# Operand stacks of the sixteen small heads: 75 rows against 128 rows, with new merge lists

## The chip, the cores and the metric

The kernel runs on one core of one Trainium2 chip. The metric is the device time of one execution in microseconds (us), from the first instruction to the last. The core's engines run side by side, each through its own list of instructions in order: TensorE (PE, matrix products; its weight loads are shown apart as PEld), VectorE (DVE), ScalarE (ACT), GpSimd (POOL), and SyncE (SP), which here only issues DMAs (data transfers). They wait for each other by semaphores. TensorE's clock is granted at one of two levels, 1.2 and 2.4 GHz; the profile gives the mean granted share as PEclk (0.50 is 1.2 GHz, 1.00 is 2.4 GHz).

## The reference

The input is 32 sequences of 256 tokens with 128 features. Each passes two blocks of the kind x + gate * f(layernorm(x) * (1 + scale) + shift), with the modulation computed once from a small condition vector:

```
x = x + ga * attnA(h)      # A: 8 heads of 64, causal, 256 x 256 scores
x = x + gb * ffnB(h)       # B: two layers (B0, B1) of windowed attention, 8 heads of 64,
                           #    each followed by a gated feed-forward (gelu, 341 wide)
x = x + ga * attnC(h)      # C: 16 heads of 8, all 256 x 256 scores, rotary positions
x = x + gb * ffnD(h)       # D: feed-forward with 4-bit quantised values, 352 wide

# attnC
scores = einsum('blhd,bshd->bhls', q, k) / sqrt(8)
out    = einsum('bhls,bshd->blhd', softmax(scores), v) @ W_o.T
```

## The kernel before

**Two lanes.** The 32 sequences are worked in 16 rounds of two. Each of the two sequences of a round is a lane (0 and 1), with its own buffers, its own four banks of PSUM and its own semaphores. A lane's work is a fixed list of steps: the phases ahead of A and core A, the phases and core of B0, of B1 and of C, then D. The program has a start section, a hardware loop of 15 rounds and an end section. Lane 1 is one stage behind lane 0: at the loop's edge lane 0 ends its core B0 and lane 1 its core A.

**Merge lists.** Each engine works both lanes' lists in one order. `TURNS` holds this order for every engine and section as run lengths: so many steps of lane 0, then so many of lane 1, and so on (`in_turns`). A step is the same on all engines (`("core", "C", "max", 3)`, `("C.stack", 0)`), and an engine that has nothing to do in it skips it. An engine waits in order: when the next instruction of one lane isn't ready, the other lane's behind it waits too. Nothing else sets the order.

**Core C.** The scores of the small heads must be exact, so each query and key value is split into three bf16 parts (`C.split`; GpSimd for the queries, VectorE for the keys) and the nine products of parts are summed in one bf16 matmul by stacking them along the contraction. A head has 8 features, so 9 * 8 = 72 rows, and 3 more rows carry the negated maximum of each query (in three parts) against rows of ones: 75 rows (`CSTACK`). The stack of a lane is the tile `k_heads`, seen as bf16. It is filled by DMA: `C.split` writes `parts` (named probs in the profile), six DMAs copy them to the memory `bounce` (L667), four read them back as 72 rows (L675), in two groups of eight heads; one DMA writes the three rows of zeros (queries) and ones (keys) (L661, `in_c_rows`); and `core_step` on SP writes the negated maxima (L685). The feed-forward of B1 and the quantisation of D use the same tile `k_heads` for other data (`gelu`, `hid`, `ff_n`), so the stack can be filled only when B1 has read its last row.

For a head, step `max` makes the 256 x 256 scores in two matmuls (L792) and VectorE takes their row maxima (L1213); step `rows` turns eight heads' maxima round (L800) and sends them to the stack; step `weights` makes the transposed scores less the maximum (L809) for ScalarE's exponential; step `values` multiplies the weights with v (L823). `max` of the first eight heads waits for `s_stack[0]`, which counts three DMAs (the constant rows and the first group), and `weights` of the first head waits for `s_rows[0]`.

Of the kernel before, what the change touches and what calls it, by code (L numbers as in the profile page):

```python
# [26 lines left out]
CSTACK = CROWS + 9 * CDH  # L27
# [143 lines left out]
BEFORE_C = (out_phases("B1") + geglu_phases(1) + [("x_of_B",)] + norm_phases(4)  # L171
# [71 lines left out]
def in_turns(turns, steps):  # L243

    at = [0, 0]
    for n, run in enumerate(turns.split()):
        L = n % LANES
        for i, step in steps[L][at[L]:at[L] + int(run)]:
# [9 lines left out]
        "start": (  # L258
            "0 1 1 1 1 1 1 1 2 1 2 1 2 1 4 3 1 3 2 1 2 1 2 1 2 1 4 1 5 2 1 1 1 2 1 2 3 1 1 2 3 1 2 1 17 1 1 2 6 1 "
            "2"  # L260
        ),
        "loop": "60 66 6 25 24 2 44 4 15 6 2 9 6 46 48 47",
        "end": (
# [7 lines left out]
        "start": "0 1 1 1 2 1 1 4 1 2 2 1 1 3 1 3 9 3 3 1 3 1 1 2 3 2 4 1 1 1 1 1 1 1 3 2 11 1 9 1 9 1 2",  # L271
        "loop": (
# [5 lines left out]
        ),  # L278
        "end": (
# [7 lines left out]
        "start": "2 4 1 1 2 1 1 1 1 2 1 1 2 2 1 2 1 1 6 4 4 1 3 1 1 2 3 2 3 1 4 3 5 1 4 1 8 1 9 1 5 1 2",  # L287
        "loop": (
# [4 lines left out]
        ),  # L293
        "end": (
# [4 lines left out]
        ),  # L299
    },  # L300
    "vector": {
        "start": "0 1 2 2 2 5 1 2 3 2 3 1 6 1 2 1 1 1 1 1 1 4 1 1 2 1 1 1 2 1 5 1 1 2 1 1 4 1 2 1 15 1 2 1 9 1 2",
        "loop": (
# [1258 lines left out]
```

## Time and profile before

| | |
|---|---|
| runs | 4683.96 us median of 3 (4673.24 to 4689.88) |
| profiled execution | 4683.94 us; span in the trace 4682.1 us |
| PE busy | 3766.3 us, 80% |
| PE weight loads | 2213.4 us, 47% |
| DVE busy | 2934.0 us, 63% |
| ACT busy | 2448.2 us, 52% |
| POOL busy | 834.8 us, 18% |
| granted TensorE clock, mean | 0.89 of full speed |
| DMA | 100.15 MB, queue of SP 7.0% of the sixteen DMA engines' time |

Busy time is the time in which an engine has at least one instruction under way; one divided by the span says how near the engine is to being the bound of the whole, though not of a stage. The chain of work that ended last holds only the last fraction of a per cent, so the reading goes by stages of one round of the loop instead: the trace repeats one pattern, and two rounds in a row took 287 and 286 us (1009 to 1296 and 1296 to 1582), with PE busy for 236.2 and 235.1 us of them.

### The profile page before, as it was taken

The numbers are of one execution on the slowest core, as the hardware profiler recorded it, in microseconds if no ns is written. First come the engines' busy times: TensorE is split into PE (matmuls) and PEld (weight loads), VectorE is DVE, ScalarE is ACT, GpSimd is POOL, SyncE is SP. The second block draws the span as 40 slices with busy tenths as digits, with TensorE's granted clock in tenths as the row PEclk, the third lists the DMA queues.
The fourth block names the chain that finished last, engine by engine and source line by source line (L and its number), as shares of the span: only waits on it lengthen the run. The fifth ranks groups of instructions, "written<-read, shape, count | busy, mean of one in ns | idle before, by whom it ended". The sixth has DMA issues, their size and how long they took to land. (4 is left out here: it accounts for less than half of the span.)

```text
span 4682.1 us, 82305 instructions
## 1 busy us (share of the span) xinstructions
PE 3766.3 (80%) x20833; PEld 2213.4 (47%) x20833; DVE 2934.0 (63%) x8376; ACT 2448.2 (52%) x7044; POOL 834.8 (18%) x968
## 2 busy tenths in 40 slices
PE   4788888888878878888787888888788887887876
PEld 3444444445444444444454454454444444444543
DVE  3666666565665666666656666666666666666665
ACT  2545546455554645546455464555545555464553
POOL 0212212021120211202112021211202112021120
PEclk9889989898898989989899898988989989898987
DMA  2010000101001010000100001000010100001001
GB/s 72 1 44 5 23 25 2 45 4 33 15 5 42 4 43 5 22 24 4 44 5 22 26 2 44 5 23 25 2 45 4 44 5 22 24 4 44 3 14 32
DMA packets 120031, 100.15 MB, mean 21 GB/s; under 512 B 13730, under 2 KB 109324, under 8 KB 119436
## 3 DMA queue, kind: packets, MB, share of 16 engines
q1 hardware_dynamic: 119532, 94.26, 7.0%
q8 instruction: 220, 3.60, 0.3%
q14 instruction: 279, 2.29, 0.2%
HBM read 51.50 MB, written 41.94 MB: 20 GB/s over the span
## 5 line engine op out<-in xcount | busy, mean ns | idle before, releaser
L1048 ACT ACTIVATE probs<-banks,negmax 128x128 f32<-128x128 f32 (+1 forms) x1536 | 626.0, 428 | 334.3 <-DVE negmax L1237 333.0
L1062 ACT ACTIVATE probsT<-banks 128x384 f32<-128x384 f32 (+1 forms) x1056 | 506.5, 526 | 438.3 <-PE banks L856 237.3
L754 POOL TENSOR_TENSOR probsT<-rz,one_col 128x256 f32<-128x256 f32 x384 | 233.8, 614 | 1902.6 <-DVE rz L1243 1902.6
L1236 DVE TENSOR_REDUCE negmax<-banks 128x1 f32<-128x128 f32 x768 | 218.7, 285 | 501.1 <-PE banks L844 496.6
L856 PE MATMUL banks<-ident,probs 128*128 128x128 f32 x2304 | 366.6, 295 | 167.7 <-DVE qk_sin L1247 115.3
L717 POOL TENSOR_TENSOR qk_cos<-qk_cos,qk_sin 128x512 f32<-128x512 f32 x256 | 324.9, 1269 | 933.3 <-DVE qk_sin L1344 933.3
L892 PE MATMUL banks<-wqkv_b,shifted 128*128 128x512 f32 x768 | 409.8, 650 | 64.8 <-DVE shifted L1325 61.8
L1213 DVE TENSOR_REDUCE neg_c<-banks 128x2 f32<-128x512 f32 x512 | 339.1, 684 | 110.1 <-PE banks L792 103.3
L856 PEld LDWEIGHTS banks<-ident,probs 128*128 128x128 f32 x2304 | 267.1, 148 | 279.9 <-issue 177.3
L844 PE MATMUL banks<-kT,qT 64*128 64x128 f32 (+1 forms) x3072 | 380.8, 369 | 0.0
L869 PE MATMUL banks<-probsT,v_ab 128*64 128x256 f32 (+1 forms) x3072 | 360.0, 358 | 0.0
L1048 ACT ACTIVATION_READ_ACCUMULATOR probs<-banks,negmax 128x1 f32 x1536 | 328.2, 214 | 0.0
L1247 DVE TENSOR_TENSOR qk_sin<-banks,hT 128x256 f32<-128x256 f32 x384 | 162.2, 422 | 265.0 <-ACT hT L1062 174.8
L1237 DVE TENSOR_REDUCE negmax<-banks 128x1 f32<-128x256 f32 x768 | 318.5, 415 | 0.0
L792 PE MATMUL banks<-k_heads 75*128 75x256 bf16 x1024 | 253.4, 352 | 79.5 <-DVE neg_c L1213 45.3
L844 PEld LDWEIGHTS banks<-kT,qT 64*128 64x128 f32 x3072 | 214.6, 197 | 132.8 <-issue 132.8
L886 PE MATMUL banks<-ident,probsT 128*128 128x128 f32 x896 | 192.9, 304 | 103.2 <-ACT probsT L1062 57.6
L869 PEld LDWEIGHTS banks<-probsT,v_ab 128*64 128x64 f32 x3072 | 196.7, 143 | 133.5 <-issue 83.0
L1098 ACT ACTIVATE k_heads<-banks 128x512 f32<-128x512 f32 x256 | 152.7, 596 | 195.7 <-PE banks L892 139.4
L1072 ACT ACTIVATE rstd<-mean_var,eps_col 128x2 f32<-128x2 f32 x192 | 56.6, 295 | 376.4 <-DVE mean_var L1273 374.1
L892 PEld LDWEIGHTS banks<-wqkv_b,shifted 128*128 128x128 f32 x768 | 141.8, 203 | 195.4 <-issue 105.2
L839 PE MATMUL banks<-mask_bf,ident_bf 128*128 128x384 bf16 x768 | 201.0, 346 | 20.9 <-ACT kT L1062 16.9
(172 smaller groups left out, 7075.3 us busy)
## 6 DMA issues: line engine op xcount, KB each, us to landing
bounce<-probs SPq DMA_DIRECT2D x192, 192.0 KB, 2.8
k_heads<-bounce SPq DMA_DIRECT2D x128, 288.0 KB
x_in<-in_x SPq DMA_DIRECT2D x32, 128.0 KB, 2.1
out_x<-x_out SPq DMA_DIRECT2D x32, 128.0 KB, 1.9
wqkv_b<-in_wqkv_b SPq DMA_DIRECT2D x1, 1536.0 KB
k_heads<-in_c_rows SPq DMA_DIRECT2D x32, 48.0 KB
k_heads<-neg_rows SPq DMA_DIRECT2D x64, 12.0 KB
wqkv_a<-in_wqkv_a SPq DMA_DIRECT2D x1, 768.0 KB
```

What stands on the lines that cost most here:

```text
L717: g.tensor_tensor(qk_cos[L][:, u, :], qk_cos[L][:, u, :], qk_sin[L][:, u % 2, :], ALU.add).then_inc(s_rotsum[L], 1)
L754: g.tensor_tensor(spread_rz(L).rearrange("p t (a d) -> p t a d", d=DH), both, one_col[:].unsqueeze(2).unsqueeze(3).broadcast_to([P, NT, 2, ...
L792: last = mm(ps(L, name)[:, t * T:(t + 1) * T], q[:, h, t * P:(t + 1) * P], k[:, h, :], start=True, stop=True)
L844: last = mm(ps(L, f"S{p}.{a}")[:, cols], qT[L][rows, c, t * P:(t + 1) * P], kT[L][rows, c, 0:(t + 1) * P], start=False, stop=True, tile_po ...
L856: last = tp(ps(L, name)[:, n * P:(n + 1) * P], pair_probs[L][:, 2 * (p % 2) + a, n * P:(n + 1) * P], ident[:])
L869: last = mm(acc[DH * a:DH * (a + 1), s * P:T], v_ab[L][:, s, 2 * c + a, :], probsT[L][:, a, s * T:s * T + T - s * P], start=(s == 0), stop ...
L892: mm(ps(L, name)[:, 0:w.shape[-1]], src[:, t * P:(t + 1) * P], w, start=True, stop=True).then_inc(sem_filled(L, name), 1)
L1048: last = f(pair_probs[L][:, b, cols], ps(L, f"S{p}.{a}")[:, cols], ACT.Exp, bias=negmax[L][:, b, t:t + 1], accum_out=z[L][:, b, t:t + 1])
L1062: f(dst, src, func).then_inc(sem_taken(L, name), 1)
L1213: v.tensor_reduce(neg_c[L][:, C_ORDER[n], :], ps(L, name).rearrange("p (t n) -> p t n", t=NT), AX_X, ALU.max, negate=True).then_inc(sem_ta ...
L1236: v.tensor_reduce(negmax[L][:, b, 0:1], both[:, a, 0:P], AX_X, ALU.max, negate=True)
L1237: v.tensor_reduce(negmax[L][:, b, 1:2], both[:, a, P:3 * P], AX_X, ALU.max, negate=True).then_inc(s_max[L], 1)
```

## The change

Three things are changed.

1. The order of rows in the stack: the 72 rows of parts come first and the 3 rows of maxima behind them. Rows 75 to 127 are filled with zeros, and every matmul of `max` and `weights` takes all 128 rows.
2. The constant rows (3 of zeros or ones and 53 of zeros, 56 rows of 16 KB) are still one DMA for each sequence. It is a step of its own, `C.rows`, that stands ahead of the layernorm before C and waits until B1's feed-forward is taken out of its bank; before, it was the first part of step `C.stack`.
3. All `TURNS` lists are replaced by others.

```
-CSTACK = CROWS + 9 * CDH
+C_DATA = 9 * CDH
+CSTACK = C_DATA + CROWS
...
-BEFORE_C = (out_phases("B1") + geglu_phases(1) + [("x_of_B",)] + norm_phases(4)
+BEFORE_C = (out_phases("B1") + geglu_phases(1) + [("x_of_B",), ("C.rows",)] + norm_phases(4)
...
     "sync": {
-        "loop": "60 66 6 25 24 2 44 4 15 6 2 9 6 46 48 47",
+        "loop": "0 22 61 19 6 2 10 14 13 6 60 31 8 93 48 19",
...
+            elif phase == "C.rows":
+                sp.wait_ge(*is_taken(L, i, "B1.y"))
+                sp.dma_start(k_heads[L][C_DATA:P].rearrange("p a n -> p (a n)"), a["c_rows"]).then_inc(s_stack[0][L], 16)
             elif phase == "C.stack":
                 sp.wait_ge(s_ksplit[L], 5 * i + 1)
                 n, = args
-                if n == 0:
-                    sp.wait_ge(s_ksplit[L], 5 * i + 1)
-                    sp.dma_start(k_heads[L][0:CROWS].rearrange("p a n -> p (a n)"), a["c_rows"]).then_inc(
-                        s_stack[0][L], 16)
...
-                    sp.dma_start(stacks[L][CROWS:CSTACK, w, heads, :], bounce[L][w].rearrange(
+                    sp.dma_start(stacks[L][0:C_DATA, w, heads, :], bounce[L][w].rearrange(
...
-                sp.dma_start(stacks[L][0:CROWS, 0, CGROUP * n:CGROUP * (n + 1), :], neg_rows[L][:, n, :]).then_inc(
+                sp.dma_start(stacks[L][C_DATA:CSTACK, 0, CGROUP * n:CGROUP * (n + 1), :], neg_rows[L][:, n, :]).then_inc(
...
-            q, k = stacks[L][0:CSTACK, 0], stacks[L][0:CSTACK, 1]
+            q, k = stacks[L][:, 0], stacks[L][:, 1]
...
-    ones = np.full((CROWS, CHEADS * T // 2), 0x3F803F80, np.uint32).view(f)
-    c["c_rows"] = np.concatenate([np.zeros_like(ones), ones], 1)
+    rows = np.zeros((P - C_DATA, 2, CHEADS * T // 2), np.uint32)
+    rows[:CROWS, 1] = 0x3F803F80
+    c["c_rows"] = rows.view(f).reshape(P - C_DATA, CHEADS * T)
```

In the orders below, a name ends in the number of its lane. Line numbers of the changed kernel are lower by 5 on the compute engines (L787 is the L792 of before, L804 the L809, L851 the L856).

**TensorE, where lane 0's first maxima (L792, on k_heads_0) stand among lane 1's attention of B1 (L856 turns its weights, L869 multiplies them with v).** Before:

```order
L886 MATMUL banks1_1<-ident,probsT_1 128x128 x2
L869 MATMUL banks1_1<-probsT_1,v_ab_1 64x256 x2
L869 MATMUL banks1_1<-probsT_1,v_ab_1 64x128 x2
...
L856 MATMUL banks1_1<-ident,probs_1 128x128 x3
...
L839 MATMUL banks1_0<-mask_bf,ident_bf 128x384 x2
L844 MATMUL banks1_0<-kT_1,qT_1 128x128 x2
L844 MATMUL banks1_0<-kT_1,qT_1 128x256 x2
...
L792 MATMUL banks0_0<-k_heads_0 128x256 x2
```

And in the changed kernel:

```order
L881 MATMUL banks1_1<-ident,probsT_1 128x128 x2
L864 MATMUL banks1_1<-probsT_1,v_ab_1 64x256 x2
L864 MATMUL banks1_1<-probsT_1,v_ab_1 64x128 x2
...
L787 MATMUL banks0_0<-k_heads_0 128x256 x2
...
L851 MATMUL banks1_1<-ident,probs_1 128x128 x3
...
L834 MATMUL banks1_0<-mask_bf,ident_bf 128x384 x2
```

The first maxima of lane 0 (four heads, of which one row is shown) moved ahead of lane 1's third turn and fourth scores. Lane 0's projection for C (L899 on w_c) also moved, ahead of lane 1's first scores of B1.

**VectorE, where lane 0's last maxima (L1213) meet lane 1's gated feed-forward (L1382).** Before:

```order
L1289 TENSOR_SCALAR normed_1<-banks1_1,mean_var_1,rstd_1 128x128 x2
...
L1213 TENSOR_REDUCE neg_c_0<-banks0_0 128x2
...
L1382 SCALAR_TENSOR_TENSOR k_heads_1<-banks1_1,b1a,k_heads_1 128x256 x2
...
L1382 SCALAR_TENSOR_TENSOR k_heads_1<-banks1_1,b1a,k_heads_1 85x256
...
L1213 TENSOR_REDUCE neg_c_0<-banks0_0 128x2
...
L1222 CAST neg_parts_0<-neg_c_0 128x16
```

And in the changed kernel:

```order
L1284 TENSOR_SCALAR normed_1<-banks1_1,mean_var_1,rstd_1 128x128 x2
...
L1208 TENSOR_REDUCE neg_c_0<-banks0_0 128x2
...
L1217 CAST neg_parts_0<-neg_c_0 128x16
...
L1377 SCALAR_TENSOR_TENSOR k_heads_1<-banks1_1,b1a,k_heads_1 128x256 x2
...
L1377 SCALAR_TENSOR_TENSOR k_heads_1<-banks1_1,b1a,k_heads_1 85x256
```

All sixteen maxima of lane 0 and the parts of the second eight now stand ahead of lane 1's feed-forward; before, the last of them stood behind it.

**TensorE, where lane 1's projection for C (L899 on hT_1 and w_c) stands among lane 0's last weights (L809) and values (L823).** Before:

```order
L823 MATMUL banks0_1<-probs_0,v_c_0 32x256 x4
...
L899 MATMUL banks1_0<-hT_1,w_c 128x256 x2
...
L809 MATMUL banks0_0<-k_heads_0 128x256 x2
...
L809 MATMUL banks0_1<-k_heads_0 128x256 x2
...
L823 MATMUL banks0_1<-probsT_0,v_c_0 32x256 x4
...
L978 MATMUL banks1_1<-w_c,hT_1 128x128 x2
```

And in the changed kernel:

```order
L818 MATMUL banks0_1<-probsT_0,v_c_0 32x256 x4
...
L804 MATMUL banks0_0<-k_heads_0 128x256 x2
...
L894 MATMUL banks1_0<-hT_1,w_c 128x256 x2
...
L818 MATMUL banks0_1<-probs_0,v_c_0 32x256 x4
...
L973 MATMUL banks1_1<-w_c,hT_1 128x128 x2
```

Lane 1's projection moved back by three heads' weights and one pair's values of lane 0: before it stood ahead of weights 10, now it stands behind weights 12. Not shown: lane 1's first eight maxima now stand in one piece, with lane 0's last two small transposes ahead of D (L886 on normed_0 and hT_0) behind them; before, these stood between the first, third and fourth of them.

## Rows read from the trace of the kernel before

**Rows 1.** One round by stages: stretch, length, busy time (count) of each engine, clock, DMA.

```profile
1048.00:1096.00 48.00, 41.55 (x263) 26.95 (x264) 28.81 (x93) 31.94 (x101) 10.11 (x12) 1.00 0.01 2
1096.00:1131.00 35.00, 25.99 (x125) 16.78 (x124) 18.94 (x54) 15.71 (x50) 8.96 (x12) 0.71 0.25 70
...
1170.00:1196.00 26.00, 19.55 (x67) 8.46 (x67) 18.23 (x55) 9.01 (x19) 0.19 (x1) 0.54 0.17 47
```

**Rows 2.** What TensorE waited for, whole span: total, times, longest.

```profile
PE banks L792 <- DMA k_heads<-bounce: 31.9, 15, 2.8
```

**Rows 3.** Lane 1's maxima and other stretches at the low clock.

```profile
1184.00:1188.00 4.00, 3.70 (x17) 1.51 (x16) 3.66 (x14) 0.69 (x2) 0.00 (x0) 0.50 0.03 7
1188.00:1191.00 3.00, 2.60 (x12) 1.36 (x12) 2.89 (x10) 1.97 (x5) 0.00 (x0) 0.50 0.00 0
...
1104.00:1108.00 4.00, 4.00 (x18) 3.29 (x17) 2.62 (x11) 2.63 (x6) 0.00 (x0) 0.50 0.00 0
...
1225.00:1229.00 4.00, 4.00 (x22) 2.77 (x20) 3.15 (x11) 1.88 (x7) 0.63 (x1) 0.57 0.02 4
```

**Rows 4.** TensorE in order of time: start, length, what; lane 0's D products.

```profile
1191.17 2.71 PE L892 MATMUL banks<-wg_q,qk_sin 128*128 128x352 f32 x4
...
1194.77 1.35 PE L892 MATMUL banks<-wu_q,qk_sin 128*128 128x352 f32 x4
```

**Rows 5.** Weight loads of bf16 operands with 75 and with 128 rows.

```profile
L792 PEld LDWEIGHTS banks<-k_heads 75*128 75x128 bf16 x1024 | 85.2, 112 | 209.9 <-DVE neg_c L1213 137.9 <-issue 62.5
...
L839 PEld LDWEIGHTS banks<-mask_bf,ident_bf 128*128 128x128 bf16 x768 | 70.6, 102 | 71.1 <-ACT kT L1062 34.5 <-issue 23.4 <-ACT x_out L1062 6.6
```

**Rows 6.** SP's DMA issues in one round: start, time of issuing, what.

```profile
1121.54 1.56 SPq L675 DMA_DIRECT2D k_heads<-bounce  x4
1139.75 15.13 SPq L685 DMA_DIRECT2D k_heads<-neg_rows  x2
...
1163.76 0.27 SPq L661 DMA_DIRECT2D k_heads<-in_c_rows  x1
1164.16 3.85 SPq L667 DMA_DIRECT2D bounce<-probs  x6
1170.12 1.56 SPq L675 DMA_DIRECT2D k_heads<-bounce  x4
```

**Rows 7.** When B1's feed-forward is taken, lane 0 and lane 1 (VectorE).

```profile
1101.46 0.48 DVE L1389 SCALAR_TENSOR_TENSOR yT<-banks,b,yT 128x256 f32<-128x256 f32 x1 [0.79 <-PE banks L968]
...
1153.48 0.48 DVE L1389 SCALAR_TENSOR_TENSOR yT<-banks,b,yT 128x256 f32<-128x256 f32 x1
```

**Rows 8.** DMA rates: stretches in which the bounce and the read back run.

```profile
1118.00:1120.00 2.00, 1.27 (x10) 0.78 (x10) 0.94 (x4) 1.56 (x8) 0.59 (x1) 0.88 1.01 291
...
1174.00:1176.00 2.00, 0.61 (x2) 0.13 (x2) 1.25 (x9) 0.50 (x2) 0.00 (x0) 0.50 0.78 223
```

**Rows 9.** TensorE around lane 0's and lane 1's first maxima.

```profile
1125.43 1.29 PE L869 MATMUL banks<-probsT,v_ab 128*64 128x256 f32 x8
1128.25 0.87 PE L856 MATMUL banks<-ident,probs 128*128 128x128 f32 x6 [1.52 <-DVE qk_sin L1247]
...
1130.24 0.61 PE L792 MATMUL banks<-k_heads 75*128 75x256 bf16 x4
...
1175.37 0.61 PE L792 MATMUL banks<-k_heads 75*128 75x256 bf16 x2 [1.82 <-DMA k_heads<-bounce]
```

**Rows 10.** The gate product at either clock, and a maximum that waited behind it.

```profile
1025.36 1.56 PE L899 MATMUL banks<-hT,w 128*128 128x256 f32 x6
...
1145.94 2.92 PE L899 MATMUL banks<-hT,w 128*128 128x256 f32 x6
...
1149.33 0.69 DVE L1213 TENSOR_REDUCE neg_c<-banks 128x2 f32<-128x512 f32 x1 [2.93 <-PE banks L792]
```

**Rows 11.** Lane 0's last pairs of weights: the values of one pair.

```profile
1162.38 1.06 PE L823 MATMUL banks<-probsT,v_c 128*32 128x256 f32 x8
...
1163.91 1.06 PE L823 MATMUL banks<-probs,v_c 128*32 128x256 f32 x8
```

More of the change, by code:

```diff
@@ L257 @@
     "sync": {
[L258 to L261, printed above, removed]
-        "loop": "60 66 6 25 24 2 44 4 15 6 2 9 6 46 48 47",
+        "start": "1 1 4 3 1 1 4 1 8 3 3 1 2 1 2 2 1 1 1 1 3 3 3 2 5 1 1 1 2 1 1 1 1 3 2 1 2 1 1 1 7 1 2 1 9 2 3",
+        "loop": "0 22 61 19 6 2 10 14 13 6 60 31 8 93 48 19",
         "end": (
[4 rows of a table removed]
[4 rows of a table added]
         ),
@@ L270 @@
     "tensor": {
-        "start": "0 1 1 1 2 1 1 4 1 2 2 1 1 3 1 3 9 3 3 1 3 1 1 2 3 2 4 1 1 1 1 1 1 1 3 2 11 1 9 1 9 1 2",
+        "start": "0 2 1 1 3 2 1 2 1 4 1 3 3 1 1 1 5 2 3 1 3 6 1 1 6 3 2 1 1 1 2 1 1 1 1 1 33",
         "loop": (
[5 rows of a table removed]
[4 rows of a table added]
         ),
         "end": (
[4 rows of a table removed]
[4 rows of a table added]
         ),
@@ L286 @@
     "scalar": {
-        "start": "2 4 1 1 2 1 1 1 1 2 1 1 2 2 1 2 1 1 6 4 4 1 3 1 1 2 3 2 3 1 4 3 5 1 4 1 8 1 9 1 5 1 2",
+        "start": "0 4 5 1 1 2 1 1 2 2 1 4 3 5 1 1 4 2 3 1 1 2 1 1 6 3 1 1 6 1 1 2 5 1 27",
         "loop": (
[4 rows of a table removed]
[4 rows of a table added]
         ),
         "end": (
[4 rows of a table removed]
[4 rows of a table added]
         ),
@@ L301 @@
     "vector": {
-        "start": "0 1 2 2 2 5 1 2 3 2 3 1 6 1 2 1 1 1 1 1 1 4 1 1 2 1 1 1 2 1 5 1 1 2 1 1 4 1 2 1 15 1 2 1 9 1 2",
+        "start": "0 1 1 2 1 3 6 2 3 3 3 4 1 2 2 2 1 2 1 1 2 2 1 1 3 2 5 3 3 1 1 2 22 1 13",
         "loop": (
[4 rows of a table removed]
[4 rows of a table added]
         ),
         "end": (
[4 rows of a table removed]
[4 rows of a table added]
         ),
@@ L316 @@
     "gpsimd": {
-        "start": "2 1 3 1 2 1 3 2 4 1 1 2 1 4 2 2 3 2 3 1 2 1 1 2 1 1 2 4 3 1 5 1 2 1 5 2 7 1 5 1 10 1 1 1 1",
+        "start": "3 1 1 1 4 2 1 3 4 1 1 1 1 4 2 2 1 6 3 1 2 2 4 3 2 1 1 2 2 1 3 2 15 1 19",
         "loop": (
-            "6 11 1 1 4 4 1 2 2 1 1 3 4 3 9 4 3 2 3 3 23 23 3 10 25 2 16 3 12 1 11 30 35 1 3 26 3 27 3 16 10 4 1 "
-            "4 2 10 1 4 3 1 4 2 5 1 3 2 3 2 3 1 2 1"
+            "0 8 11 4 1 2 1 5 1 2 1 2 1 2 8 3 3 3 7 2 3 1 19 16 4 7 61 10 1 5 3 26 35 34 3 4 3 9 11 16 9 1 9 7 3 "
+            "9 3 21 3 6 2 1"
         ),
         "end": (
[4 rows of a table removed]
[3 rows of a table added]
         ),
```

64 rows, old and new, of the table TURNS are left out of this document.

## The prediction, made before the changed kernel was run

> **What bounds the kernel now.** I read the page's busy shares first. TensorE is busy for 80% of the span and no other engine for over 63%, yet it idles for 4682.1 - 3766.3 = 916 us, so it is not a bound that holds everywhere. The reader is to see next that the work repeats: two rounds of 287 and 286 us have the same busy times, and the loop has 15 rounds. So I read one round by stages [rows 1]. In the middle of lane 0's and lane 1's attention (1048 to 1096) PE is busy for 41.55 of 48 us at the full clock: there it is the bound. From 1096 to 1131 it is busy for 26.0 of 35 us at 0.71 of the clock: lane 0 waits for its operand stack of C, lane 1's attention of B1 runs alone, and its chain of short steps (scores, maximum, exponential, turn, values) leaves gaps on every engine. From 1170 to 1196, with lane 1's maxima and lane 0's quantisation, DVE is busy for 18.2 of 26 us and the clock is 0.54. The waits of PE give the size of the one that hangs on the stack's DMAs: 31.9 us in 15 waits, so 2.1 us a round [rows 2]. A gain in the small heads is thus a gain of latency or of clock in two stages of some 30 us each, and not of PE's work.
>
> **The padding.** It adds no instruction to a compute engine and no column to a matmul. Loading weights of 128 rows costs what loading those of 75 costs: 102 against 112 ns in the mean [rows 5]. So by itself it adds 0 us, and the question is what the clock does. In 1184 to 1191, nearly all of PE's time is matmuls with 75 rows; PE is busy for 3.70 of 4 and 2.60 of 3 us, and the clock stays at 1.2 GHz. In 1225 to 1229 PE is busy for 4.00 of 4 us, all with 128 rows, and the clock comes back within the stretch (0.57 in the mean). But in 1104 to 1108 it is also busy for 4.00 of 4 us with 128 rows, and stays at 0.50 [rows 3]. So the trace allows, but doesn't force, that 75 rows count for less than 128.
>
> If they do, the clock of lane 1's stage comes back some microseconds earlier. What is that worth? Up to 1191 nothing: DVE is busy for 3.66 of 4 and 2.89 of 3 us there [rows 3], and PE waits for it. At 1191.17 lane 0's four gate products take 2.71 us, where four of the same shape take 1.35 us once the clock is back at 1194.77 [rows 4]. That is 1.36 us a round, and it stands in front of ScalarE's silu and lane 0's D. Bounds: 0, if the rows don't count, and -(3.70 + 2.60 + 2.71) / 2 = -4.5 us a round, if DVE were no bound. I take half of 1.36, -0.7 us a round, since the two readings are about even for me.
>
> [...]
>
> **The constant rows.** Before, their DMA is issued ahead of the first bounce and takes SP 0.27 us, with the bounce following 0.40 us after it (1163.76, 1164.16) [rows 6]. This chain ends in the wait of [rows 2], so its going is worth between 0 and -0.4 us a round; the bounce waits for GpSimd's parts as well, so I take -0.2. The new DMA moves 56 * 16 KB = 896 KB in place of 48 KB. At the 291 and 223 GB/s of [rows 8] that is 3.2 to 4.1 us, for each sequence. Is it covered? Lane 0's can start when B1's feed-forward is taken, at 1101.46 + 0.48 = 1101.9, and its first maximum is at 1130.24: 28 us. Lane 1's can start at 1153.96 [rows 7], but on SP's queue it stands behind lane 0's second row of maxima, issued at 1139.75 + 15.13 = 1154.9. It is over by 1159 to 1160, with the load of the next input behind it, and lane 1's first bounce starts at 1164.16: some 4 us are left. Nothing else of SP is due between. So I cost it at 0; without that cover it would be 4 us a round in lane 1. Behind C.rows on SP stand only the same lane's input load and stack; the order of SP's queue otherwise stays as it was.
>
> **The lists.** Of the places where the orders differ, three bear on a stage that waits.
>
> First, lane 0's maxima in front of lane 1's third turn. Lane 1's chain shows what the stack's DMAs take: four issues from 1170.12, and the first maximum, which waited for them for 1.82 us, starts at 1175.37, 5.25 us later [rows 6, 9]. Lane 0's are issued from 1121.54, so its first eight heads are ready at 1126.8. But its first maximum starts at 1130.24, because lane 1's third turn (which waited 1.52 us) and fourth scores stand before it [rows 9]. Lane 1's second values end at 1125.43 + 1.29 = 1126.7, so in the new order the first maximum finds its stack ready, and starts 3.4 us earlier. The projection is also further ahead in the order, so the stack should be no later. Lane 1's third turn, ready at 1128.25, then waits for four heads, until 1129.5 to 1130. Net between 0 and -3.4 us a round; I take -2.0, the earlier start less most of lane 1's delay.
>
> Second, all of lane 0's maxima in front of lane 1's feed-forward. Now VectorE waits 2.93 us for a maximum whose matmul stands behind a gate product of 2.92 us at 1.2 GHz; the same six take 1.56 us at 2.4 GHz [rows 10]. In the new order no maximum stands behind it, and this stall goes. What is late next is lane 1's gate itself, which is behind one more maximum and may still run at the low clock. Between 0 and -2.9 us a round; I take half, -1.5.
>
> Third, lane 1's projection for C stands behind three more heads' weights and a pair's values. A pair takes 1163.91 - 1162.38 = 1.53 us [rows 11], so three heads are 2.3 us. Everything of lane 1's stack is that much later, against lane 0's core, and the wait of 2.1 us before its first maximum grows by up to 2.3 us. Part of it is filled by DVE's and ACT's work for lane 0. Between 0 and +2.3 us; I take +1.5. In the other stages of the round the orders swap neighbours, with nothing that I can put a sign to: 0, within 1 us to either side. The start and end sections have lists of their own; there I take 0, within 10 us.
>
> **The sum.** A round: -0.7 - 0.2 - 2.0 - 1.5 + 1.5 = -2.9 us. Times 15 rounds: -43.5 us. The profiled execution took 4683.94 us, and the median of the runs is 4683.96, so nothing is to be carried over: 4683.9 - 43.5 = 4640 us.
>
> **The rivals.**
>
> The gains come together (4575 us). Padding gives the full 1.4, the first place 3.4, the second 2.9, the constant rows 0.4, and the third costs 0.8: -7.3 us a round, -109 us. For it speaks that each end is read from a row, and that a stage at 0.54 and one at 0.71 of the clock have the most to give; against it, that what one lane gains is waited for by the other at the loop's edge.
>
> The clock goes by busy time alone, and padding does nothing (4651 us). The sum without the first term is -2.2 us a round, -33 us. For it speaks the stretch at 1104, against it the one at 1184 [rows 3].
>
> No change that can be told (4684 us). The first two places shift slack that isn't on the path: DVE was waiting for lane 1 in both, and lane 0 waits later, for lane 1's C. Then -0.9 of padding and rows stands against +0.9 of the third place.
>
> Slower (4735 us). Lane 1's stack is the path. Its projection is 2.3 us later, and the eight maxima of lane 1 in one piece push lane 0's last transposes ahead of D behind three to five more maxima of some 0.7 us each, so lane 0's quantisation is 2.1 us later; the first two places give 1 us together. That is +3.4 us a round, +51 us. It decides from the point where lane 0's D, and not lane 1's C, is what the next round's core A waits for. Against it speaks that PE is free for 6 of 26 us in this stage [rows 1].
>
> **How the numbers follow.** The forecast of 4640 has 0.32, the large gain 0.17, the clock by busy time alone 0.15, no change 0.16, slower 0.20. About 0.3% of 4684, 14 us, is what a measurement of this kernel can tell from no change. The forecast, the large gain and the second rival are on the faster side: 0.64. No change has 0.16 and slower 0.20. The range must take in cases of both signs: it goes from 4572, just under the large gain, to 4712, which leaves out about half of the slower case and a little of the large gain. The forecast's own range is 4605 to 4670.
>
> **What would show it.** Right: L787 and L804 in place of L792 and L809 take as long as before at each clock; the constant rows are issued before lane 0's and lane 1's projection and no maximum waits for them; lane 0's first maximum starts within 1 us of lane 1's second values; no wait near 2.9 us of a maximum for its matmul; the wait for the stack grows from 2.1 to 3 or 4 us a round; the mean clock rises from 0.89 by 0.01. Wrong: a first maximum of lane 0 that waits for its stack's DMAs; a clock that stays at 1.2 GHz up to the gate products of D, which would take the first term away; a round longer than 287 us; or a stack's DMA that meets the 896 KB.

## The result, and the profile after

The changed kernel takes 4814.01 us (median of 4 runs, 4807.89 to 4825.88) against 4686.26 us of the kernel before in the same comparison (4673.24 to 4689.88). The ratio is 1.0281, with a 95% interval of 1.0253 to 1.0309: 128 us slower. I had forecast 4640 us, faster, and a range up to 4712. Both are wrong.

The profiled execution took 4825.88 us, the longest of the four. These lines of its page answer to the table of before: span, busy time of each engine with its share and count of instructions, the TensorE clock in 40 slices, and the DMA total.

```profile
span 4824.1 us, 82305 instructions
PE 3745.0 (78%) x20833; PEld 2214.6 (46%) x20833; DVE 2958.7 (61%) x8376; ACT 2457.6 (51%) x7044; POOL 838.8 (17%) x968
PEclk9889989899898988989899998998989989898887
DMA packets 122079, 127.94 MB, mean 27 GB/s; under 512 B 14082, under 2 KB 109676, under 8 KB 119788
```

TensorE does the same number of instructions in 21 us less (3745.0 against 3766.3), at a mean clock of 0.896 in place of 0.890. So its idle time grew from 916 to 1079 us. The whole loss, and more, is waiting.

The stages that answer to [rows 1], each moved by the 40 us that this kernel is behind at that point:

```profile
1088.00:1136.00 48.00, 40.77 (x268) 26.38 (x268) 27.84 (x92) 33.29 (x105) 9.98 (x13) 1.00 0.01 2
1136.00:1171.00 35.00, 22.36 (x122) 14.79 (x121) 22.42 (x59) 15.25 (x47) 10.18 (x13) 0.86 0.38 98
1210.00:1236.00 26.00, 18.10 (x63) 8.01 (x62) 18.42 (x53) 6.14 (x14) 0.19 (x1) 0.54 0.20 61
```

In the second and third stretch PE is busy for less (22.36 in place of 25.99 us, 18.10 in place of 19.55), at 0.86 and 0.54 of the clock, where it was 0.71 and 0.54. A matmul of `max` takes 348 ns in the mean (352 before) and one of `weights` 291 (301). In the list of waits (what waited for what: us in total, times, longest) these answer to [rows 2] and to a wait that had been small:

```profile
PE banks L787 <- DMA k_heads<-bounce: 85.5, 32, 4.3
PE banks L881 <- POOL qk_cos L722: 137.9, 76, 6.0
```

The wait for the stack is now 2.7 us in the mean and stands in both lanes, where it was 2.1 in lane 1 alone. TensorE's wait for GpSimd's rotated queries and keys was 8.0 us in 23 times. The worst case of the loop stands in each round (4.65 or 4.66 us each time):

```profile
1303.57 1.11 PE L881 MATMUL banks<-ident,qk_cos 128*128 128x128 f32 x4 [4.66 <-POOL qk_cos L722]
```

To place the loss I measured milestones in every trace: how long after lane 0's first bounce DMA of the round a certain product starts, as a mean over 13 rounds of the loop. C.out is the product behind core C (on w_c), D gate the one on wg_q, "A ends" and "B0 ends" the output products of the cores (on wo_a, wo_b). "Old order" is explained below.

| us behind lane 0's bounce | before | after | old order |
|---|---|---|---|
| lane 0: C.out | 55.6 | 56.1 | 56.2 |
| lane 1: C.out | 102.5 | 108.7 | 101.6 |
| lane 1: D gate | 118.1 | 126.1 | 116.1 |
| lane 0: A ends | 129.5 | 124.2 | 129.0 |
| lane 1: A ends | 183.5 | 188.2 | 182.7 |
| lane 0: B0 ends | 187.4 | 192.5 | 187.4 |
| later of B1 of lane 0, B0 of lane 1 | 252.1 | 259.1 | 252.4 |
| next bounce (the round) | 285.4 | 294.2 | 285.1 |

A round is 8.8 us longer. Up to lane 0's C.out, which holds all three places that I had weighed in core C, the two kernels are even. Then lane 1's way from C to D gets 6 to 8 us late while lane 0's A ends 5 us early, and 4.7 to 5.1 us remain once both have passed. Another 3.7 us come behind B0. The start section is later too: the first bounce is at 278.3 in place of 256.1 us.

### The profile page after: what moved, and what is told of

Same layout as the page of the kernel before. It is cut to its first block and busy times, and to the rows that moved or that the text cites. A ratio compares the mean times of both kernels' runs of the same rounds, so it can differ in the third digit from the quotient of the medians.

```text
span 4824.1 us, 82305 instructions
## 1 busy us (share of the span) xinstructions
PE 3745.0 (78%) x20833; PEld 2214.6 (46%) x20833; DVE 2958.7 (61%) x8376; ACT 2457.6 (51%) x7044; POOL 838.8 (17%) x968
## 5 line engine op out<-in xcount | busy, mean ns | idle before, releaser
L851 PE MATMUL banks<-ident,probs 128*128 128x128 f32 x2304 | 353.0, 289 | 158.8 <-DVE qk_sin L1242 100.8
L887 PE MATMUL banks<-wqkv_b,shifted 128*128 128x512 f32 x768 | 402.7, 652 | 55.0 <-DVE shifted L1320 47.8
L851 PEld LDWEIGHTS banks<-ident,probs 128*128 128x128 f32 x2304 | 255.6, 144 | 275.1 <-issue 165.3
L787 PE MATMUL banks<-k_heads 128*128 128x256 bf16 x1024 | 243.6, 348 | 155.7 <-DMA k_heads<-bounce 85.5
L864 PE MATMUL banks<-probsT,v_ab 128*64 128x256 f32 (+1 forms) x3072 | 339.9, 343 | 0.0
L881 PE MATMUL banks<-ident,qk_cos 128*128 128x128 f32 x1024 | 205.5, 365 | 153.3 <-POOL qk_cos L722 137.9
L881 PEld LDWEIGHTS banks<-ident,qk_cos 128*128 128x128 f32 x1024 | 164.7, 189 | 204.0 <-issue 184.3
L887 PEld LDWEIGHTS banks<-wqkv_b,shifted 128*128 128x128 f32 x768 | 147.9, 204 | 208.1 <-issue 119.9
L881 PE MATMUL banks<-ident,probsT 128*128 128x128 f32 x896 | 187.6, 300 | 69.7 <-ACT probsT L1057 57.7
```

The lines of the kernel that those rows point to most:

```text
L787: last = mm(ps(L, name)[:, t * T:(t + 1) * T], q[:, h, t * P:(t + 1) * P], k[:, h, :], start=True, stop=True)
L851: last = tp(ps(L, name)[:, n * P:(n + 1) * P], pair_probs[L][:, 2 * (p % 2) + a, n * P:(n + 1) * P], ident[:])
L864: last = mm(acc[DH * a:DH * (a + 1), s * P:T], v_ab[L][:, s, 2 * c + a, :], probsT[L][:, a, s * T:s * T + T - s * P], start=(s == 0), stop ...
L881: last = tp(ps(L, name)[0:rows, col:col + P], src, ident[:])
L887: mm(ps(L, name)[:, 0:w.shape[-1]], src[:, t * P:(t + 1) * P], w, start=True, stop=True).then_inc(sem_filled(L, name), 1)
```

## The experiments

All were timed against the kernel before on the same chip; I give the difference of the two medians. The ratios come from all runs and not from the medians, so the two can part by a few microseconds. "Old order" means the merge order of the kernel before on every engine, with the step `C.rows` put in ahead of `C.qk`; all kernels have 128 rows unless said. The length of the lists moves the line numbers: L848, L754, L854 here are the L881, L787, L887 of the changed kernel.

**1. Order or padding?** Four kernels:

```
 e1_old_order:  128 rows, C.rows;  TURNS: the old order
 e1_rows75:     TURNS: the new order
-            q, k = stacks[L][:, 0], stacks[L][:, 1]
+            q, k = stacks[L][0:CSTACK, 0], stacks[L][0:CSTACK, 1]
-                sp.dma_start(k_heads[L][C_DATA:P]...
+                sp.dma_start(k_heads[L][C_DATA:CSTACK]...
 e1_tail_C:     start, end, and loop up to lane 0's C.tok and lane 1's C.split: new; behind it old
 e1_tail_B0:    start, end, and loop up to lane 0's qk 0 of B0 and lane 1's A.qk 2: new; behind it old
```

> The changed kernel (128 rows, constant rows as a step of their own) with the merge order of the kernel before on every engine. Theory A (the loss of 128 us is the order of the loop's second half): 4670 to 4690 us, no slower than the kernel before. Theory B (the 128 rows or the 896 KB of constant rows cost the time): 4800 to 4815 us, as the changed kernel. Theory C (both share): in between, 4720 to 4770.

> The changed kernel with its new order, but 75 rows in each matmul of the small heads and only the 3 constant rows sent (48 KB). Theory A: 4805 to 4820 us, as the changed kernel, and 5 to 10 more if the 128 rows had given clock back. Theory B: 4680 to 4690. The difference to the changed kernel is what padding and the 896 KB are worth together under this order.

> The changed kernel, but in the loop the steps from lane 0's token step behind C and lane 1's split of C to the loop's end stand in the order of the kernel before, on every engine. Start and end sections and the first half of the round (which holds the two places that I had expected to gain 3.5 us a round, and the one to lose 1.5) keep the new order. Theory A: the round goes from 294 back to 285 or 286 us, 4690 to 4705 us in all, where the rest over 4684 is the start and end sections (10 us each by the trace). Theory C (the loss is spread over the whole round): 4740 to 4780.

> As the run before, but only the last part of the loop is in the old order: from lane 0's first queries of B0 and lane 1's third A projection on. It holds the place where TensorE waited 4.66 us for GpSimd's rotated keys with nothing of lane 1 beside it, since lane 1's attention of A stood behind lane 0's turns of B0. Theory A in its narrow form (this one place): 4690 to 4710 us, as the run with the larger piece. If other places of the second half carry it: 4740 to 4800 us.

| | us | less before | ratio, 95% interval |
|---|---|---|---|
| e1_old_order | 4679.45 | -5.5 | 0.9978 (0.9959 to 0.9996) |
| e1_rows75 | 4857.99 | +173.1 | 1.0378 (1.0351 to 1.0405) |
| e1_tail_C | 4749.54 | +64.6 | 1.0130 (1.0107 to 1.0152) |
| e1_tail_B0 | 4814.10 | +129.2 | 1.0270 (1.0237 to 1.0303) |

The order costs everything, and the padding nothing: theory B fell. But theory A was too simple. The second half of the round gives back only half. And its last part gives nothing, though it holds the wait of 4.66 us shown above. In `e1_tail_B0` that wait is gone (the waits of this kind fall from 137.9 to 61.8 us in all) and lane 1's output leaves at 149.2 us behind the bounce in place of 159.7, but its A still ends at 188.1 us. Taking away the longest wait in the list alone gave nothing.

**2. One part of the loop at a time.** The old order, with the new one in a single part:

```
 loop of every engine, cut at steps of lane 0 / lane 1
 part B:  from the loop's start to C.qk / first scores of B1
 part C:  from there to C.tok / C.split
 part A:  from there to qk 0 of B0 / A.qk 2
 ends:    the start and end sections
```

> The old order everywhere (with 128 rows; 4679 us measured), and the new one only in the loop between lane 0's token step behind C and its first queries of the next B0. There lane 0's attention A stands ahead of lane 1's token step, output and quantisation. Theory D (lane 1's way from C through D to its A is the path, and the new order makes it 6 to 8 us later, of which 4 to 5 stay): about 289 us a round in place of 285.1, 4735 to 4745 us; lane 1's output product of C at 108 us behind lane 0's bounce, in place of 101.6. Rival (what costs is the wait for GpSimd's rotated keys, which stands behind this stretch): 4675 to 4690.

> The old order everywhere, and the new one only from the loop's start to lane 0's projection of C. There all four query and key products and a value product of lane 0's B1 stand ahead of lane 1's turns of B0. Theory E (lane 1's turns and first scores come later, TensorE waits alone for GpSimd, and lane 0's core B1 ends some 3.5 us later): +3.5 to +4 us a round, 4730 to 4740 us. Rival (the second half of the round does it all): 4675 to 4690.

> The old order everywhere, and the new one only from lane 0's projection of C to the end of its core C. These are the three places of my prediction by themselves. The prediction's theory: -2.0 - 1.5 + 1.5 = -2 us a round against the old order, about 4650 us. Theory F (the first maxima only wait for the stack's DMAs in place of standing behind lane 1, 2.7 us twice a round): 0 to +0.5 us a round, 4680 to 4690 us.

> The old order in the loop, the new one in the start and the end section alone. My prediction took 0 for them, within 10 us. By the traces the first bounce of lane 0 is 17 to 22 us later under the new order, and the end 4 us longer: 4695 to 4705 us. If the first round of the loop takes that up: 4680 to 4690.

Measured: A +61.0 us (ratio 1.0130, 1.0113 to 1.0147); B +166.6 (1.0355, 1.0330 to 1.0379); C +45.3 (1.0104, 1.0085 to 1.0122); ends +83.2 (1.0167, 1.0143 to 1.0192). That couldn't be: the ends alone cost 83 us, with a round of 290.7 us, though the loop was meant to be the old one. The trace showed why. At the seam behind part A, the lists of the three kernels B, C and ends had one more difference: lane 1's steps from its third A product to its last quantisation step stood behind lane 0's first layernorm of B0. On TensorE these are lane 1's last two A products and its values, on VectorE the last five quantisation steps of lane 1. TensorE, old order and then `e2_new_ends`, at the same place of a round (start, length, what; in brackets the wait before it):

```profile
1532.47 1.13 PE L861 MATMUL banks<-hT,wqkv_a 128*128 128x256 f32 x4
1533.44 1.89 PE L914 MATMUL banks<-qk_sin,wo_a 128*128 128x256 f32 x8
...
1539.50 0.43 PE L848 MATMUL banks<-ident,normed 128*128 128x128 f32 x2 [1.36 <-DVE normed L1251]
1540.31 0.87 PE L848 MATMUL banks<-ident,ff_h 128*128 128x128 f32 x6 [0.38 <-DVE ff_h L538]
```

```profile
1573.29 1.99 PE L919 MATMUL banks<-qk_sin,wo_a 128*128 128x256 f32 x8 [0.61 <-DVE qk_sin L1214]
...
1579.26 0.68 PE L853 MATMUL banks<-ident,normed 128*128 128x128 f32 x2 [2.88 <-DVE normed L1256]
1579.73 3.62 PE L866 MATMUL banks<-hT,wqkv_a 128*128 128x256 f32 x8
...
1587.42 0.87 PE L853 MATMUL banks<-ident,ff_h 128*128 128x128 f32 x6 [1.57 <-DVE ff_h L543]
```

The products on `hT,wqkv_a` of lane 1 had filled the time ahead of lane 0's layernorm. Moved behind it, they leave a wait of 2.88 us and are then done alone, and TensorE waits once more, for VectorE's last quantisation of lane 1 (ff_h), which now also stands behind the layernorm.

The changed kernel has the same placement, and has it for all of lane 1's A products and values:

```profile
1288.10 0.43 PE L881 MATMUL banks<-ident,normed 128*128 128x128 f32 x2 [2.03 <-DVE normed L1284]
1288.38 1.95 PE L894 MATMUL banks<-hT,wqkv_a 128*128 128x256 f32 x8
```

So it is a part of the new order, and not only of the seam. `e1_tail_B0` and `e2_new_A` have it too, by their lists. That the first of these gained nothing therefore says nothing of this placement.

**3. The same without the seam**, and the padding alone under the old order:

> As the run of the loop's first part in the new order, but without its second difference: there lane 1's last two A products and its values also stood behind lane 0's first layernorm of B0. Theory G (that seam alone costs 4.5 to 5.5 us a round, since VectorE then does lane 1's second quantisation behind lane 0's work): 75 us less, 4775 to 4790 us, which leaves the new order of this part 6 us a round of its own. If the seam costs nothing: 4856 again.

> As the run of core C's part in the new order, without the same seam. This is what my prediction's three places do alone. The prediction's theory gives -2.0 - 1.5 + 1.5 = -2.0 us a round against the old order: 4650 us. In the run with the seam, lane 0's output left 1.4 us earlier behind its bounce than in the old order, before the seam: 4679 - 15 * 1.4 = 4658. If the places shift only slack (lane 0 then waits for lane 1 later): 4679.

> The old order in the whole loop, word for word, and the new one in the start and end sections, without the seam. Theory G: 4773 - 75 = 4698 us, so 15 to 20 us for the two sections, where my prediction took 0 within 10. If the seam costs nothing: 4773.

> The old order with 75 rows and the constant rows (3, not 56) as a step of their own. It parts the padding from the early constant rows where nothing else is changed. My prediction: padding -0.7 us a round and rows -0.2, so this is 10 us above the 4679 of the old order with 128 rows, and 3 us under the kernel before: 4681 to 4690. If the padding is worth under the old order what it was under the new one (44 us): 4723. If it does nothing: 4679.

| | us | less before | ratio, 95% interval |
|---|---|---|---|
| e3_new_B | 4743.88 | +54.4 | 1.0119 (1.0092 to 1.0146) |
| e3_new_C | 4669.21 | -20.3 | 0.9960 (0.9945 to 0.9975) |
| e3_new_ends | 4692.13 | +2.6 | 1.0010 (0.9997 to 1.0023) |
| e3_old_75 | 4686.35 | -3.1 | 0.9993 (0.9982 to 1.0003) |

Theory G holds in kind: the seam alone costs 112, 66 and 81 us in the three pairs of runs, where it had said some 75 for each. Against the old order (-5.5), part B now costs 60 us, part A (with the placement at the seam) 66, the ends 8, and part C gains 15. The gain of part C against the old order is not clear of noise, as the two intervals overlap. The sum is 119 us; the changed kernel is 133 us over the old order. What is left of 14 us is within what four such differences are uncertain by.

`e3_new_C` is faster than both the kernel before and the changed one, and shows my three places by themselves. Lane 0's first maximum, behind its bounce, moves from 15.9 to 11.4 us, the DMA of its second eight maxima from 39.5 to 36.6, lane 1's bounce from 49.0 to 48.4, C.out of lane 0 from 56.2 to 54.7, and lane 0's A ends at 127.7 in place of 129.0. At the next bounce 0.5 us are left. The list of waits, old order and then `e3_new_C`:

```profile
PE banks L754 <- DMA k_heads<-bounce: 20.7, 15, 2.1
```

```profile
PE banks L754 <- DMA k_heads<-bounce: 60.9, 30, 3.7
```

**4. The two costly parts halved.**

```
 e4_new_B1:  new from the loop's start to lane 0's out B1 / lane 1's gate 0;  e4_new_B2: the rest of part B
 e4_new_A1:  new from part A's start to lane 0's A scores 0 / lane 1's C.tok;  e4_new_A2: the rest of part A
```

> The old order (4679 us), and the new one only in the first half of the part that costs 65 us: from the loop's start to lane 0's output product of B1 and lane 1's token features behind B0. There a value product of lane 0's B1 stands ahead of lane 1's turns of B0, and the pairs of the two cores alternate otherwise. Theory H (the cost is in the second half): 4679 to 4695. Theory E (lane 1's turns later): 4735 to 4745.

> The other half of that part: from there to lane 0's projection of C. There lane 1's third and fourth query and key products of B1 stand behind lane 0's token features and gate, and lane 0's features and projection for C stand behind lane 1's turns of B1, which wait for GpSimd. Theory H: 50 us or more of the 65, 4730 to 4745 us, with TensorE's waits for GpSimd's rotated products up from 10 to some 60 us. Theory E: 4679 to 4695.

> The old order, and the new one only in the first half of the part that costs 71 us: from lane 0's token step behind C to its first scores of A. There lane 1's first eight maxima stand in one piece, ahead of lane 0's last features for D. My prediction's rival that was slower (lane 0's D is late and decides): +3.4 us a round, 4730 us. Theory D (the other half carries it): 4679 to 4695.

> The other half: from lane 0's first scores of A to its first queries of B0. There lane 0's pairs of A stand ahead of lane 1's token step behind C, output product and D.h. Theory D (lane 1's way through D to its A is the path): 50 us or more of the 71, 4730 to 4750 us, with lane 1's gate product of D 8 to 11 us later behind lane 0's bounce than the 116 us of the old order. The rival: 4679 to 4700.

| | us | less before | ratio, 95% interval |
|---|---|---|---|
| e4_new_B1 | 4692.57 | +7.7 | 1.0019 (1.0008 to 1.0029) |
| e4_new_B2 | 4736.78 | +51.9 | 1.0101 (1.0072 to 1.0130) |
| e4_new_A1 | 4762.28 | +77.4 | 1.0162 (1.0129 to 1.0195) |
| e4_new_A2 | 4748.97 | +64.1 | 1.0126 (1.0099 to 1.0152) |

Part B is as theory H has it: 13 us over the old order in B1, 57 in B2, and its turns wait. TensorE at the end of a round, old order and then `e4_new_B2`:

```profile
1392.32 0.68 PE L848 MATMUL banks<-ident,xT 128*128 128x128 f32 x2 [2.01 <-DVE xT L1358]
1392.79 3.79 PE L848 MATMUL banks<-ident,qk_cos 128*128 128x128 f32 x16
...
1399.80 3.02 PE L861 MATMUL banks<-hT,w_c 128*128 128x256 f32 x8
```

```profile
1406.15 0.69 PE L848 MATMUL banks<-ident,xT 128*128 128x128 f32 x2 [3.23 <-DVE xT L1358]
1408.14 1.96 PE L848 MATMUL banks<-ident,qk_cos 128*128 128x128 f32 x8 [1.30 <-POOL qk_cos L689]
...
1416.34 3.19 PE L861 MATMUL banks<-hT,w_c 128*128 128x256 f32 x8
```

From lane 0's xT to its projection for C (w_c) it is 7.5 us in the old order and 10.2 in the new. Of lane 1's four query and key products, the third had been moved behind lane 0's layernorm and the fourth behind lane 0's gate, so the turns that need them (qk_cos) come before GpSimd is done, and lane 0's features and projection stand behind these turns. The forecast of 60 us for that wait was too high: it grows from 9.9 to 30.6 us in the lists of waits, which is a third of the loss.

```profile
PE banks L848 <- POOL qk_cos L689: 9.9, 31, 1.6
```

```profile
PE banks L848 <- POOL qk_cos L689: 30.6, 42, 1.8
```

The wait for xT is longer too (3.23 in place of 2.01 us in the rows above); what else makes up the loss was not taken apart.

Part A was not as I thought. Over the old order the halves cost 83 and 70 us, and together (`e2_new_A`) they cost 66. They are thus not two costs that add up. Lane 1's C.out is at 101.6 us in the old order, at 107.2 with A1, 109.2 with A2 and 109.9 with both; the ends of A follow at 182.7, 189.6, 187.9 and 188.7. Two ways lead to the late C.out. In A1, lane 0's projections for A and its last product of D stand ahead of lane 1's last weights and values, and TensorE is busy throughout:

```profile
1220.37 1.13 PE L853 MATMUL banks<-wqkv_a,hT 128*128 128x512 f32 x2
1221.33 0.85 PE L847 MATMUL banks<-ident,ff_h 128*128 128x128 f32 x6
...
1222.55 1.06 PE L784 MATMUL banks<-probs,v_c 128*32 128x256 f32 x8
1223.53 1.56 PE L974 MATMUL banks<-k_heads,wd_q 128*128 128x256 f32 x6
```

Lane 1's last values start at 1227.64 there, 102.7 us behind the bounce at 1124.90; in the old order it is 1213.01 - 1118.60 = 94.4. In A2, lane 0's first pair of A stands ahead of lane 1's token step, and it waits for ScalarE:

```profile
1227.69 0.55 PE L818 MATMUL banks<-ident,probs 128*128 128x128 f32 x3 [1.66 <-ACT probs L1010]
...
1231.51 1.09 PE L848 MATMUL banks<-ident,probsT 128*128 128x128 f32 x6
...
1233.69 0.43 PE L848 MATMUL banks<-ident,normed 128*128 128x128 f32 x2 [0.29 <-DVE normed L1388]
```

The row of 1231.51 holds lane 1's token step. In the old order it is at 1215.86, 97.3 us behind the bounce; here it is 106.6 behind the one at 1124.94.

But the late C.out is not shown to be what costs the time in A2 or in part A as a whole. Both also have the placement of the seam, and that alone (`e2_new_ends`), with lane 1's C.out on time at 102.3 us, ends lane 1's A at 188.1; A2 ends it at 187.9. No run has A2 without it, so the share of each is open. A1 doesn't have this placement. But in A1 lane 0's A is late as well, at 135.6 us in place of 129.0, while with both halves it ends at 125.3. Some of A1's cost may thus come from its meeting with the old order behind it.

**5. The other direction.** If lane 1's way to D is the path, putting it earlier should gain.

```
 base: e3_new_C
-f(k) = lane 0 steps ahead of lane 1's step k, for k from C.tok to x_out
+f(k) = max(lane 0's A scores 0, f(k) - s)     s = 1 (e5_adv1), 3 (e5_adv3); all four compute engines
```

> The best order so far (core C's part new, the rest old, 4669 us), with lane 1's steps from its token step behind C to its output moved ahead by one step of lane 0's list (on every engine, not ahead of lane 0's first scores of A). Theory D read the other way: putting lane 1's way to D 6 to 8 us later cost 4.5 us a round, so putting it earlier gains something: 1 us a round, 4655 us. If lane 0's attention, which goes back by as much, is as near to being the path: 4669 or more.

> The same with three steps. Lane 1's token step, output product and D.h then stand ahead of all but lane 0's first pair of A. Theory D: 2 to 3 us a round, 4625 to 4640 us. If lane 0's attention is the path from there on: lane 1's output some microseconds earlier behind lane 0's bounce, but lane 0's own A later, and 4669 to 4720 us.

Measured: `e5_adv1` 4881.58 us, +196.8 (ratio 1.0414, 1.0397 to 1.0431); `e5_adv3` 4791.89 us, +107.2 (1.0219, 1.0195 to 1.0243). Theory D fell in this direction. With one step, lane 1's C.out comes 1.4 us earlier (99.0 us), but lane 0's A ends at 137.7 in place of 127.7, and lane 1's own D gate at 118.1 in place of 114.9. TensorE there:

```profile
1261.80 1.71 PE L818 MATMUL banks<-ident,probs 128*128 128x128 f32 x6 [2.18 <-ACT probs L1010]
...
1281.51 0.87 PE L818 MATMUL banks<-ident,probs 128*128 128x128 f32 x6 [4.28 <-DVE qk_sin L1209]
```

and VectorE, which waits for ScalarE in its turn:

```profile
1280.94 0.42 DVE L1209 TENSOR_TENSOR qk_sin<-banks,hT 128x256 f32<-128x256 f32 x1 [5.19 <-ACT hT L1024]
```

So in this part neither lane alone is the path. Each engine is in order, and here a step that stands one place early, with its input not there, holds up the other lane: TensorE waits for VectorE, which waits for ScalarE in the same turn-taking. Whether some other shift gains here stays open; these two don't.

## Why the prediction was wrong

**The step that failed** is the sentence on the rest: "In the other stages of the round the orders swap neighbours, with nothing that I can put a sign to: 0, within 1 us to either side." Part B measured +4.0 us a round (60 / 15) and part A +4.4 (66 / 15). Together that is 8.4 of the 8.9 us (133 / 15) that the changed kernel is over the old order. I had shown three places and valued the others at nothing because I had not followed them. Their instructions are the same, but a lane's step that is moved behind a step of the other lane that isn't ready waits with it. The placement at the seam, which the new order has in part A, shows the scale: 66 to 112 us by itself. How part A divides between it and lane 1's late way from C to D is open, and of part B's second half a third is shown, as the wait for GpSimd.

**Start and end sections:** 0 within 10 us was taken; 8 us were measured (+2.6 against -5.5). The first bounce comes at 275.4 us in place of 261.0, but the last round takes 291.5 in place of 305.7 us.

**The padding.** The clock at the spot went as I had thought, its size there was over my choice, and its worth for the whole kernel is not clear of noise. Under the old order the profile groups lane 0's and lane 1's gate products of D in one row: mean ns of a matmul with 75 rows, and then with 128:

```profile
L854 PE MATMUL banks<-wg_q,qk_sin 128*128 128x352 f32 x128 | 68.5, 676 | 15.2 <-DVEq L1254 14.7 <-ACT qk_sin L1024 0.5
```

```profile
L854 PE MATMUL banks<-wg_q,qk_sin 128*128 128x352 f32 x128 | 52.7, 538 | 22.4 <-DVEq L1254 21.9 <-ACT qk_sin L1024 0.5
```

Lane 0's four products take 2.63 us in the mean with 75 rows, at the low clock in 15 of 16 rounds, and 1.44 us with 128 rows, in none. So the clock comes back earlier with 128 rows, and the 1.36 us of [rows 4] come back almost whole (1.2). I had taken 0.7 for that. But the whole kernel gains only 2 us by the differences of the medians (-5.5 against -3.1) and 7 by the ratios (0.9978 against 0.9993), with intervals that overlap: 0.2 to 0.5 us a round, which may be nothing. In the traces lane 1's products are 1.7 us earlier with 128 rows by the 81st us of a round, and of that 0.4 us are left at the next bounce; the rest is waited for before it. Under the new order the padding, with the larger constant rows, is worth 45 us (+173.1 against +127.8), though there it does not bring this product's clock back: 14 of 16 are still low, mean 631 ns. Why it is worth more there is open; by the traces the same products come 0.7 us earlier by the 20th us of a round, 1.5 by the 35th and 1.7 by the 79th, and 1.5 are left at its end. The Trainium skill ("TensorE: Matmul & The Clock Gate", section "What's actually happening") has the clock follow from how busy the PE has been. Here two kernels with the same instructions, columns and order (`e3_old_75` and `e1_old_order`) differ in the rows of these matmuls and in the 848 KB of constant rows beside them, and the clock differs, though in the 10 us before these products PE is busy for longer with 75 rows (7.7 against 6.9 us in the mean). That the rows and not the DMA do it is my reading; no run parts the two. My rival that took the clock to go by busy time alone falls for the spot by this reading, but 2 to 7 us of the whole kernel do not part it from the forecast.

**The constant rows.** They were covered, as I had said: no maximum waits for them. But they were slower than the 3.2 to 4.1 us that I had taken from [rows 8]. SP's issues in the changed kernel and the stretches behind the two transfers (with the load of x behind each):

```profile
1142.63 0.37 SPq L654 DMA_DIRECT2D k_heads<-in_c_rows  x1
...
1155.55 4.57 SPq L662 DMA_DIRECT2D bounce<-probs  x6
1162.13 1.56 SPq L670 DMA_DIRECT2D k_heads<-bounce  x4
...
1196.70 0.33 SPq L654 DMA_DIRECT2D k_heads<-in_c_rows  x1
1197.34 0.42 SPq L650 DMA_DIRECT2D x_in<-in_x  x1
1206.16 3.47 SPq L662 DMA_DIRECT2D bounce<-probs  x6
```

```profile
1142.00:1149.50 7.50, 4.05 (x18) 3.43 (x19) 6.07 (x20) 2.58 (x7) 2.64 (x3) 0.64 0.66 140
1149.50:1153.00 3.50, 3.50 (x20) 2.75 (x20) 1.30 (x2) 1.21 (x3) 0.70 (x1) 0.80 0.00 0
1196.00:1202.00 6.00, 6.00 (x49) 2.89 (x48) 2.96 (x13) 3.88 (x9) 0.00 (x0) 1.00 0.74 156
```

At 140 to 156 GB/s the 896 KB take about 6 us, and after 1149.50, which is 6 us ahead of lane 0's bounce, nothing of it is left.

**Place 1** (-2.0). In the new order lane 0's first maximum did move ahead against its bounce, by 4.5 us in `e3_new_C` and by 3.0 in the changed kernel (12.1 in place of 15.1), but in the changed kernel it does not find its stack ready, which I had named as a sign of being wrong:

```profile
1163.44 0.87 PE L864 MATMUL banks<-probsT,v_ab 128*64 128x256 f32 x8
1167.44 0.61 PE L787 MATMUL banks<-k_heads 128*128 128x256 bf16 x4 [3.13 <-DMA k_heads<-bounce]
```

The issues of the stack begin at 1162.13 and the maximum starts 5.31 us later, which is the 5.25 that I had read in lane 1 [rows 6, 9]. The other end moved: lane 1's second values, 1.29 us at the low clock in [rows 9], are done 3.1 us too early now. **Place 2** (-1.5). The wait of 2.93 us of a maximum is gone, and in its place lane 1's gate waits, as I had named:

```profile
1188.56 2.92 PE L894 MATMUL banks<-hT,w 128*128 128x256 f32 x6 [0.24 <-ACT hT L1080]
...
1193.01 1.27 DVE L1377 SCALAR_TENSOR_TENSOR k_heads<-banks,b1a,k_heads 128x256 f32<-128x256 f32 x3 [3.11 <-PE banks L894]
```

**Place 3** (+1.5) did not come: lane 1's bounce is 0.6 us earlier in `e3_new_C`, since all of lane 0's maxima and weights are. The three together: I summed -2.0 us a round, and the runs show -15 us / 15 = -1.0 (the ratios, 0.9960 against 0.9978, give -0.6). That is a third to half of the size, and since the intervals of the two runs overlap, the direction is likely from the milestones but not shown by the times. On the way the gain is 4.5 us at the first maximum, 2.9 at the second row of maxima and 1.3 to 1.5 behind them; between the last core and the next bounce it shrinks to 0.5.

**The rivals.** "Slower" had the sign (4735 us), and its place was in part A: A1 holds the eight maxima of lane 1 in one piece, and costs 83 us over the old order. But its reason was lane 0's D late by 2.1 us, and lane 0's output leaves only 0.8 us later (100.7 against 99.9). Up to there it is lane 1 that is late, behind lane 0's projections.

## What to carry to other kernels

Where two streams share in-order engines, don't take an unread swap of a merge order as neutral: one short stretch of one lane, moved behind a wait of the other, cost 66 to 112 us of 4680. Value each stretch of the round, or bound the unread ones by what one such misplacement costs, not by 0. The longest new wait in the list need not be the loss: here its going alone gave nothing, while a stage that is early (lane 0's A by 5 us) pointed to the lane that was late. And before a difference between spliced lists is put down as a fault of the splice, look whether the new order has it as well: here it did, in the very part that cost most.

## What the runs showed of the hardware

The number of rows in use seems to count for the clock: the same products on wg_q take 676 ns in the mean behind matmuls of 75 rows and 538 behind those of 128. In lane 0 they run at the low clock in 15 of 16 rounds with 75 rows, in the kernel before and in `e3_old_75`, and in none in `e1_old_order`.

Rounds of one kernel differ by 8 us with the same instructions. Two rounds in a row of `e3_new_C`:

```profile
1685.27:1966.26 280.99, 226.05 (x1303) 132.71 (x1303) 180.87 (x521) 152.64 (x443) 51.74 (x60) 0.93 0.10 27
1966.26:2255.30 289.04, 233.98 (x1300) 136.58 (x1299) 180.44 (x521) 152.29 (x440) 51.90 (x61) 0.89 0.10 26
```

VectorE and ScalarE are busy for the same time in both, TensorE for 8 us less in the first, at a clock of 0.93 against 0.89. Lane 0's projection for C is one of the products that met the low clock in one and the full clock in the other:

```profile
1961.07 1.99 PE L861 MATMUL banks<-hT,w_c 128*128 128x256 f32 x8 [0.73 <-ACT hT L1047]
```

```profile
2248.43 3.77 PE L861 MATMUL banks<-hT,w_c 128*128 128x256 f32 x8 [0.73 <-ACT hT L1047]
```

A term of 1 or 2 us a round, as all of mine were, is thus read from means over the rounds, and not from one.
